# An RWKV block with a mixture-of-experts layer: four row tiles of the first expert are loaded, turned and put through the up products while phase one drains

**Profile.** One profiled execution on the slowest core, in us unless ns is written; L12 is line 12 of the kernel. 1 busy time (PEld: TensorE's weight loads), 2 busy tenths in 40 slices (PEclk: granted clock), 3 DMA queues, 4 the chain that ended last, 5 costly groups with the idle time before them and its releaser, 6 DMA issues. The chain is left out here.

```text
span 951.9 us, 19088 instructions
## 1 busy us (share of the span) xinstructions
PE 857.3 (90%) x6919; PEld 729.3 (77%) x6920; DVE 493.7 (52%) x1205; ACT 457.7 (48%) x841; POOL 453.0 (48%) x494
## 2 busy tenths in 40 slices
PE   3999889999998973499999999999799999999996
PEld 2778767777777752389988989889689888889885
DVE  5887788888788863143344252343153343242340
ACT  3567666666666661154344354344154344353331
POOL 5454666556666555036334536136336235536114
PEclk9999999999999985599999999999899999999998
DMA  4830331112111112514412615314514413513113
GB/s 145 341 141 26 102 109 49 48 46 74 36 36 36 52 53 79 193 40 101 91 40 84 108 43 111 77 39 100 94 40 106 86 39 90 102 40 41 17 13 44
DMA packets 50470, 74.01 MB, mean 78 GB/s; under 512 B 5056, under 2 KB 42176, under 8 KB 50368
## 3 DMA queue, kind: packets, MB, share of 16 engines
q1 hardware_dynamic: 35488, 53.46, 17.2%
q0 software_dynamic: 14592, 19.18, 12.0%
q10 hardware_dynamic: 288, 0.01, 0.0%
HBM read 38.41 MB, written 34.22 MB: 76 GB/s over the span
## 5 line engine op out<-in xcount | busy, mean ns | idle before, releaser
L1456 PE MATMUL p<-xh,whi 128*128 128x512 f32 (+1 forms) x532 | 203.9, 383 | 15.6 <-PEq L1141 5.5
L1230 POOL TENSOR_TENSOR wlo<-wraw,whi 128x448 fp32r<-128x448 f32 x84 | 103.3, 1229 | 238.8 <-ACT whi L1270 238.8
L1457 PE MATMUL p<-xl,whi 128*128 128x512 f32 (+1 forms) x532 | 202.6, 381 | 0.0
L1384 DVE TENSOR_TENSOR hid<-gated,p 128x512 f32<-128x512 f32 (+1 forms) x133 | 86.0, 646 | 224.8 <-ACT gated L1283 224.8
L1458 PE MATMUL p<-xh,wlo 128*128 128x512 f32 (+1 forms) x532 | 202.3, 380 | 0.0
L1283 ACT ACTIVATE gated<-p 128x512 f32<-128x512 f32 (+1 forms) x133 | 75.1, 564 | 200.1 <-PE p L1458 200.1
L1247 POOL DMA_INDIRECT out<-ysb,index x80 | 125.3, 1567 | 83.2 <-ACT ysb L1301 52.4
L1475 PE MATMUL py<-whi,hh 128*128 128x256 f32 x469 | 134.8, 287 | 0.0
L1477 PE MATMUL py<-whi,hl 128*128 128x256 f32 x469 | 132.7, 283 | 0.0
L1476 PE MATMUL py<-wlo,hh 128*128 128x256 f32 x469 | 132.3, 282 | 0.0
L1456 PEld LDWEIGHTS p<-xh,whi 128*128 128x128 f32 x532 | 101.3, 190 | 37.9 <-issue 12.1
(11 more groups left out here) (154 smaller groups left out, 1369.8 us busy)
## 6 DMA issues: line engine op xcount, KB each, us to landing
wraw<-in_w SPq DMA_DIRECT2D x24, 896.0 KB
disp<-wraw SPq DMA_DIRECT2D x16, 662.5 KB, 9.7
xtok<-disp SPq DMA_DIRECT2D x16, 530.0 KB, 5.2
x_ring<-in_x SPq DMA_DIRECT2D x16, 256.0 KB, 3.8
out<-x SPq DMA_DIRECT2D x16, 256.0 KB
xtok<-disp SPq DMA_DIRECT2D x8, 265.0 KB, 5.8
out<-ysb,index POOLq DMA_INDIRECT x80
disp<-row,slot_i POOLq DMA_INDIRECT x64
```

The costliest lines, as they stand in the source:

```text
L1230: nc.gpsimd.tensor_tensor(wlo[e.const % 2][m][:, cut], wraw[k][:, cut], whi[e.const % 2][m][:, cut].bitcast(F32), ALU.subtract).then_inc(w ...
L1384: nc.vector.tensor_tensor(hid[k][:, 0:w], gated[k][:, 0:w], p3[k][:, 0:w], ALU.mult).then_inc(hid_ready, 1)
L1456: nc.tensor.matmul(dst[:, 0:w], hi[m][:, wcut], xh[xcut], start=(kt == 0), stop=False)
L1457: nc.tensor.matmul(dst[:, 0:w], hi[m][:, wcut], xl[xcut], start=False, stop=False)
```

**Starting point.**

| what | value |
|---|---|
| median of three runs | 953.82 us |
| the profiled execution's own time | 953.76 us |
| its span in the trace | 951.9 us |
| PE, PEld busy | 857.3 us (90%), 729.3 us (77%) |
| DVE, ACT, POOL busy | 493.7 us, 457.7 us, 453.0 us |

**Reference program.**

```python
x = x + rwkv(layernorm(x))      # token shift, r/k/v/g projections, 16 heads of 16,
                                # decayed state along T, group norm, gelu gate, Wo
h = layernorm(x)
p = softmax(h @ gate_w.T)                    # 8 experts
_, sel = top_k(p, 2)                         # two experts for each token
# in each sequence an expert keeps its first 320 tokens, later ones are dropped
for e in range(8):
    rows = tokens kept for e
    y = (silu(rows @ w1[e]) * (rows @ w3[e])) @ w2[e]    # 256 -> 896 -> 256
    out[rows] += p[rows, e] * y
return x + out
```

**Modification.** Expert 0 takes its chunks in the order 1, 0, 2. Chunk 1 of expert 0, rows 0 to 511 of its part of `disp`, is loaded by SP once the scatters of blocks 0 to 11 are done, turned, split and put through its seven up steps inside the drain of phase one, in PSUM banks of phase one. A lower bound on the slot counter after block 11 keeps later blocks out of these rows. The tiles that both phases use are allocated once, some of them over buffers of phase one that are free by then. The drain's iterations are written out by hand, in another order, on GpSimd, ScalarE, VectorE and TensorE; `keep_y` is parted from `square_y`. The wait for all scatters moves from GpSimd in phase one to SP in phase two, ahead of the load of expert 0's other six tiles. Phase two begins with the down products of chunk 1; the split of expert 1's weights, 12 pieces over chunks 1 and 2 before, goes two pieces a step into chunk 2.

```diff
+EARLY = 1                      # chunk (2, 4): tiles 2 to 5
+EARLY_B = 3 * SPB - 1          # block 11
+def chunk_order(e):
+    return [EARLY, *(c for c in range(NCH) if c != EARLY)] if e.reg is None and e.const == 0 else list(range(NCH))
...
 # phase_a, sync
+                if b == EARLY_B + 2:
+                    for k in range(2):
+                        sp.wait_ge(sent[k], SENT * (EARLY_B + 1) // 2)
+                    sp.dma_start(kept.xtok[:, EARLY_T, :], early_rows).then_inc(rows_in, 16)
...
 # phase_a, gpsimd
-            for c in range(-2, STEPS + 5):
+            for c in range(-2, TAIL):
...
-            for k in range(2):
-                pool.wait_ge(sent[k], SENT * STEPS // 2)
+            mixed_g(15); decayed_r(15); scatter(11); weight_low(10)
+            norm2(13); gated(14); weight_low(11); scatter(12)
+            norm2(14); gated(15); scatter(13)
+            norm2(15); early_index(); scatter(14); scatter(15)
...
 # phase_a, scalar
+            def early_hi(i):
+                act.wait_ge(turned, i + 1)
+                nc.scalar.copy(kept.xh[:, i, early_cols], early_turned[i]).then_inc(xh_ready, 1)
+            def early_gate(f):
+                act.wait_ge(h_done, f + 1)
+                wait(act, hid_ready, f - 1)
+                nc.scalar.activation(kept.gated[f % 2][:], early_p1[f % 2], ACT.Silu).then_inc(gated_ready, 1)
+            def early_hidden_hi(f):
+                act.wait_ge(hid_ready, f + 1)
+                nc.scalar.copy(kept.hh[:, f, :], kept.hid[f % 2][:]).then_inc(hh_ready, 1)
...
 # phase_a, vector, slots(b)
+                        if b == EARLY_B:
+                            chain.link(nc.vector.tensor_tensor(base[:], base[:], early_end[:], ALU.max))
...
 # phase_a, tensor
+            def early_up(f):
+                if f == 0:
+                    pe.wait_ge(xl_ready, KT)
+                    pe.wait_ge(wlo_ready, 2 * WP)
+                    pe.wait_ge(attm_ready[HGS - 1], TPS * STEPS)
+                    pe.wait_ge(y_ready, STEPS)
+                    pe.wait_ge(ysq_ready, STEPS)
+                wait(pe, hid_ready, f - 1)
+                for m, dst in ((0, early_p1[f % 2]), (1, early_p3[f % 2])):
+                    for kt in range(KT):
+                        wcut = slice(kt * F + f * P, kt * F + (f + 1) * P)
+                        nc.tensor.matmul(dst, whi[m][:, wcut], kept.xh[:, kt, early_cols], start=(kt == 0), stop=False)
+                        nc.tensor.matmul(dst, whi[m][:, wcut], kept.xl[:, kt, early_cols], start=False, stop=False)
+                        ins = nc.tensor.matmul(dst, wlo[m][:, wcut], kept.xh[:, kt, early_cols], start=False, stop=(kt == KT - 1))
+                ins.then_inc(h_done, 1)
-            for c in range(-1, STEPS + 4):
+            for c in range(-1, TAIL):
...
+            within(15, 1, 3); count(12); early_turn(0); early_turn(1)
+            turn2(13); project_o(14); logits(13); group_sums(15); early_up(0)
+            spread(15); count(13); early_up(1)
+            turn2(14); project_o(15); logits(14); early_up(2); early_up(3)
+            count(14); turn2(15); logits(15); early_up(4)
+            count(15); early_up(5); early_up(6)
...
 # phase_b, sync
+            for k in range(2):
+                sp.wait_ge(sent[k], 16 * TPS * 2 * STEPS // 2)
             load_rows(At(0))       # without its first part
...
 # phase_b, tensor
-            for i in range(TB - 1):
-                turn(At(0), i)
+            def first(e):
+                t0, n = CHUNKS[EARLY]
+                for t in range(t0, t0 + n - 1):
+                    down(e, t)
+                for i in range(2, TB - 1):
+                    turn(e, i)
+                down(e, t0 + n - 1)
+                rest_where_taken(e)
+                up(e, 2)
+                down_rest(e, 0)
+                last_chunk(e)
```

More of the change, by code:

```diff
@@ L67, with chunk_at, tiles_done, tile_order @@
 COMMON = ST - REST
+CW = max(n for _, n in CHUNKS) * P
+EARLY = 1
+EARLY_T = slice(CHUNKS[EARLY][0], sum(CHUNKS[EARLY]))
+EARLY_B = 3 * SPB - 1
+EARLY_ROWS = CHUNKS[EARLY][1] * P
+def chunk_order(e):
+    return [EARLY, *(c for c in range(NCH) if c != EARLY)] if e.reg is None and e.const == 0 else list(range(NCH))
+def chunk_at(e, c):
+    return chunk_order(e).index(c)
+def tiles_done(e, q):
+    return sum(CHUNKS[c][1] for c in chunk_order(e)[:q + 1])
+def tile_order(e):
+    return [t for c in chunk_order(e) for t in range(CHUNKS[c][0], sum(CHUNKS[c]))]
+def tile_at(e, t):
+    return tile_order(e).index(t)
 class At:
@@ L165, in build, with __init__ @@
             wlo.append([sb2(f"wlo1_{m}", [P, NW], F32R) for m in range(3)])
-            phase_b(nc, sb2, ps2, ctx, sem, ident, whi, wlo, wraw, w1, w2, w3, taken, disp, out)
+            phase_b(nc, sb2, ps2, ctx, sem, ident, whi, wlo, wraw, w1, w2, w3, taken, disp, out, kept)
+class Kept:
+    def __init__(self, nc, sb):
+        self.xtok = sb("xtok", [P, ST, ROW])
+        self.xh = sb("xh", [P, KT, SLOTS], F32R)
+        self.xl = sb("xl", [P, KT, SLOTS], F32R)
+        self.gated = [sb(f"gated{k}", [P, CW]) for k in range(2)]
+        self.hid = [sb(f"hid{k}", [P, CW]) for k in range(2)]
+        with ExitStack() as ctx:
+            part = lambda name, shape: ctx.enter_context(nc.sbuf_tensor(name, shape, F32))
+            self.w_in_sb = [part(f"w_in_sb{k}", [P, KT, C]) for k in range(4)]
+            self.k_dec = part("k_dec", [P, TPS, C])
+            self.rT = part("rT", [P, KT, W])
+            self.kT = part("kT", [P, KT, W])
+        self.hh = sb("hh0", [P, FT, CW], F32R)
+        with ExitStack() as ctx:
+            part = lambda name, shape: ctx.enter_context(nc.sbuf_tensor(name, shape, F32))
+            self.mixed = [part(f"mixed{k}", [P, KT, W]) for k in range(4)]
+            self.r_pair = part("r_pair", [P, KT, 2, W])
+            self.diff = part("diff", [P, KT, W])
+        self.hl = sb("hl0", [P, FT, CW], F32R)
+        self.weight = sb("weight0", [P, ST])
+        self.index = sb("index0", [P, ST], I32)
 def expert_views(w1, w3, w2):
@@ L317, in phase_a @@
     NPIECE, PIECE0 = 3 * WP, 4
+    TAIL = STEPS - 1
     def wait(eng, s, n):
@@ L492, in _ @@
                 chain.reset()
-            for k in range(2):
-                pool.wait_ge(sent[k], SENT * STEPS // 2)
+            mixed_g(15)
+            decayed_r(15)
+            scatter(11)
+            chain.reset()
+            weight_low(10)
+            norm2(13)
+            gated(14)
+            weight_low(11)
+            scatter(12)
+            chain.reset()
+            norm2(14)
+            gated(15)
+            scatter(13)
+            chain.reset()
+            norm2(15)
+            early_index()
+            scatter(14)
+            chain.reset()
+            scatter(15)
+            chain.reset()
         @block.scalar
@@ L552, in keep_y, with square_y @@
                     nc.scalar.copy(y[:], pY[:]).then_inc(y_ready, 1)
+            def square_y(b):
+                if 0 <= b < STEPS:
+                    for g in range(HGS):
+                        act.wait_ge(intra_done[g], TPS * (b + 1))
                     wait(act, ssum_done, b)
@@ L640, in _ @@
                 scaled(c - 1)
+            normed2(12)
+            receptance(15)
+            turned2(12)
+            square_y(14)
+            weight_high(11)
+            key(15)
+            logit_exp(12)
+            keep_y(14)
+            value(15)
+            group_rstd(14)
+            normed2(13)
+            scaled(14)
+            gate(15)
+            square_y(15)
+            early_hi(0)
+            early_hi(1)
+            turned2(13)
+            keep_y(15)
+            logit_exp(13)
+            group_rstd(15)
+            normed2(14)
+            scaled(15)
+            early_gate(0)
+            turned2(14)
+            early_gate(1)
+            logit_exp(14)
+            early_hidden_hi(0)
+            early_gate(2)
+            normed2(15)
+            early_hidden_hi(1)
+            turned2(15)
+            early_gate(3)
+            logit_exp(15)
+            early_hidden_hi(2)
+            early_hidden_hi(3)
+            early_gate(4)
+            early_gate(5)
+            early_hidden_hi(4)
+            early_gate(6)
+            early_hidden_hi(5)
+            early_hidden_hi(6)
         @block.vector
@@ L875, in _ @@
                 chain.reset()
+            normed_y(13)
+            mixing(15, 1)
+            mask_scores(14, 1)
+            tally(11)
+            state_b(14)
+            mixing(15, 2)
+            slots(11)
+            chain.reset()
+            logit_max(12)
+            residual(13)
+            stats2(13)
+            decayed_k(15)
+            best_two(12)
+            group_var(14)
+            mask_scores(15, 0)
+            tally(12)
+            normed_y(14)
+            state_a(15)
+            mask_scores(15, 1)
+            slots(12)
+            chain.reset()
+            early_lo(0)
+            early_lo(1)
+            residual(14)
```

(228 more changed lines are left out.)

139 lines of the change are left out of this document (83 added, 56 removed).

**Outcome.** Faster: a run takes 2.6% less time than it did.

The changed kernel takes 928.85 us (median of 8 runs, 926.95 to 929.75) against 953.78 us for the kernel before (8 runs, 952.69 to 954.97). The ratio is 0.9735, with a 95% interval of 0.9724 to 0.9746: 24.9 us less. The profiled execution took 927.53 us, its span is 925.4 us.

A forecast was written before the change was run, and what follows sets the result against it. TensorE bounds phase two but not the seam; 11.7 us for the start plus 19.7 for the chunk, less 2 for turns, made 29.4, less 2 for lengthening and 2 for weights, net 25.4: 928.4 us, range 919 to 939.

The forecast's parts named there:

- The start of phase two: At the seam, phase two opens with ready down products at about 386 instead of 397.65 us: 11.7 us come back.
- Three tiles of down products: At the opening of phase two, 63 matmuls taking 7.3 us, behind which the other rows load and land.
- The chunk of products: One chunk of up products leaves the path that sets the end, saving 19.7 us at full clock.
- TensorE has room in the drain: In phase one's drain, TensorE is idle 6 us in each 10, room for 19.7 us of products.
- 2 us of lengthening: In phase one's drain, 2 us lost because products stand in order with the logits and counts the last scatters need.
- The turns of chunk 2: In phase two, turning chunk 2 stays on the path, costing about 2 us.
- The allowance of 2 us for expert 1's weights: In phase two, 2 us lost because the split of expert 1's weights is packed into one chunk.
- The feared case: Half-clock drain ends phase one some 20 us later, weight split stalls expert 1 10 or more: about 956 us; 3% slower.

**Why the prediction was right, and where two of its allowances were not.**

Main cause: TensorE got 84 matmuls of work, one chunk of expert 0's up products, into a drain where it used to wait, and phase two no longer opens with a load and a turn. The kernel went from 953.78 to 928.85 us. With the same early rows, but the products left in phase two (and chunk 1's down tiles behind chunk 2's up products), it took 946.56 us: the early rows alone bring 7.2 us over the kernel before. Moving the products into the drain brings another 17.7 us, down to 928.85, or 22.1 us, down to 924.47, if the last of chunk 1's down tiles stays behind chunk 2's up products.

The forecast was 928.4 us. Step by step:

- **The start of phase two, put at 11.7 us earlier for TensorE's first useful product, was right.** The first product of phase two moved from 397.65 to 385.32 us, 12.3 us. In the kernel before, phase two began at 386.17, its rows landed for a turn at 390.06, and turning and splitting took until 397.65; these 11.5 us are gone. The other 0.9 us are the seam itself. The scatter wait moved off GpSimd takes the time from its last scatter to phase two from 7.4 to 5.6 us; with that wait put back it was 7.6 us. Three tiles of down products were to hide the load of the other rows in 7.3 us; they took 9.4 us (385.32 to 394.73), starting at half clock, and TensorE found the rows there.
- **The chunk of products, put at 19.7 us, was right.** The kernel after does it in the drain at a granted clock of 1.00.
- **"TensorE has room in the drain" was right, and more so than written.** Over 343 to 372 us it is busy for 26.8 of 29 us, where it was busy for 16.8. The forecast allowed 2 us of lengthening. From the last `within` product of block 15 to the last scatter it is 35.5 us in the kernel after (343.10 to 378.62), and 35.7 us with the new order alone and no products in it (340.97 to 376.70): the products lengthen nothing. The last scatter is 0.8 us later than in the kernel before, but block 10's last scatter, ahead of the first product, is already 0.7 us later (313.80 and 313.11). The fuller engine keeps the 2.4 GHz level, at which the drain's own work is shorter: a `project_o` of 8 matmuls that took 3.16 us at 355.50 takes 1.99 us at 356.16.
- **The turns of chunk 2, put at 2 us, took 0.8 us**, since they now run at full clock.
- **The allowance of 2 us for expert 1's weights named the wrong place.** The weights themselves came in time: TensorE's wait for their low parts in expert 1 is 0.5 us before and after. The loss is at the end of chunk 2. Its down products now follow its up products at once, where chunk 1's down products used to stand between. TensorE waits 3.1 us for the last hidden split, and behind it two tiles are slow, as 1.4 us into the first the granted clock falls to 0.50, the 1.2 GHz level. About 0.6 us of the wait does come from the packed weight split: ScalarE does two of its pieces between the last gate and the last cast that the wait hangs on, which begins 0.6 us after its tile is ready (0.2 us with one piece, in the kernel before). No run takes the pieces away, so this share is read from the traces alone. With twelve matmuls in that wait whose result nobody reads, the clock stayed at 1.00, and the stretch from chunk 2's up products to expert 1 was 36.9 instead of 38.5 us, so this is 3.1 + 1.6 = 4.7 us.

The sum by the trace, up to expert 1's first product: 12.3 for the start, + 19.7 for the chunk, - 0.8 for turns, - 0.6 for a branch, - 4.7 for the wait and its clock = 25.9 us, which is what the two traces show (463.29 and 437.36 us). These are single executions, 26.2 us apart in all; the medians are 24.9 us apart, and where the rest goes is not shown. The half-clock start of phase two costs about 2 us in both kernels and cancels. The forecast took off 6 us as turns, drain and weights; the kernel lost 6.1 us as turns, a branch, a wait and the clock. The number was good because these cancelled, not because each was known.

The feared case, a drain held at half clock and phase one 20 us longer, didn't come. Its nearest measurement is the kernel with all seven product steps behind the last count: the drain then keeps its holes, the products start at half clock (0.77 us for the first, 0.40 for the last), and the time is 937.81 us, 9.0 over. Even this is 16 us faster than before. The hand-written order of the drain without the products gave 953.69 us, ratio 0.9998, so it has no share in the gain by itself; it matters as the place for the products.

The Trainium skill, in "TensorE: Matmul & The Clock Gate", section "HAM oscillation — how this bites in real kernels", says that waits between bursts of matmuls bring the throttle back, so that the next burst starts cold, and that such loops should be arranged to keep the engine warm. By that rule, which the forecast did not price inside phase two, the wait ahead of chunk 2's down products costs more than its length; the trace agrees on the cost, 1.6 us more, but here the burst starts at full clock and goes cold 1.4 us in.

**What to carry to other kernels.**

A drain or prologue in which the bounding engine waits on a serial chain of small steps is room for independent work of the next phase, and that work is worth most between the steps: with the same products behind the chain the kernel was 9 us slower here, though still 16 us faster than before. When work is moved away, look at what it covered where it stood; taking chunk 1 out of phase two uncovered a wait for a split that cost 4.7 us with its clock. And find which engine ends a phase last before pricing a longer tail: here VectorE and ScalarE could end some 4 us later before phase two moved.

**What the runs showed that was not expected.**

- After its last scatter issue GpSimd holds the end of phase one back for 5.6 us, the same in the changed kernel, with the products back in phase two (378.14 to 383.76 us) and with the moved down tile (379.34 to 384.96). In the kernel with the products behind the last count, where VectorE is last, phase two starts 0.6 us after it. What GpSimd does in these 5.6 us no run here shows.
- The clock fell 1.4 us after a wait of only 3.1 us behind four turns, and in the kernel with the products in phase two it was down at the end of a wait of 3.1 us behind eight turns, where the next chunk took 2.6 us longer. Waits of 1.6 us behind four turns, at the start of expert 1, left it at 1.00.
- A change of ScalarE's table between two functions costs 1.3 us here. Timeline of the kernel after, where the copy on the first of these lines is followed by a Silu:

```profile
368.84 1.24 ACT L736 CAST hh<-hid 128x512 fp32r<-128x512 f32 x2
...
370.10 1.28 ACT L732 ACT_TABLE_LOAD   x1
...
371.40 0.60 ACT L732 ACTIVATE gated<-pS 128x512 f32<-128x512 f32 x1
```

The cast ends at 370.08 and the Silu starts at 371.40. The Trainium skill, in "ScalarE: Activation LUTs", section "What ACT_TABLE_LOAD costs", gives 1.28 us for the load, which the trace confirms, and about 1.38 us for a drain with it; no such drain stands between these rows, so here the measurement decides.
